# Column sums of a symmetrised adjacency: a VectorE accumulator replaced by TensorE matmuls with a column of ones

**Profile.** How to read it: one execution, slowest core, us unless ns; L and a number is a source line. 1 busy time by engine, 2 the same in 40 slices (tenths; PEclk the granted TensorE clock), 3 DMA queues, 4 the chain that set the end, 5 groups by cost and what they waited for, 6 DMA issues and landing times. The chain is left out here.

```text
span 105.8 us, 1194 instructions; the slowest of 8 cores (102.4 to 105.8 us)
## 1 busy us (share of the span) xinstructions
PE 70.1 (66%) x348; PEld 57.5 (54%) x348; DVE 69.7 (66%) x143; ACT 54.7 (52%) x135; POOL 41.7 (39%) x50
## 2 busy tenths in 40 slices
PE   0003174179985279749977798999799999996000
PEld 0001162168864177637654676788588888895000
DVE  0006473684961655499897999999888541099980
ACT  4002037337383049174573945876656532678970
POOL 7000362853954645833415055224322230017760
PEclk9999999999999955795999999999999999999975
DMA  2999999998989999998899999999910000000045
GB/s 39 266 209 253 315 348 276 311 366 259 273 261 312 301 323 300 288 326 217 299 244 315 319 326 278 318 290 323 346 70 0 0 0 0 6 0 0 19 180 198
DMA packets 6054, 23.21 MB, mean 219 GB/s; under 512 B 672, under 2 KB 1312, under 8 KB 4896
## 3 DMA queue, kind: packets, MB, share of 16 engines
q1 hardware_dynamic: 6048, 23.14, 70.8%
HBM read 22.09 MB, written 1.05 MB: 219 GB/s over the span
## 5 line engine op out<-in xcount | busy, mean ns | idle before, releaser
L583 PE MATMUL psum<-S_hi,xh 128*128 128x512 f32 (+1 forms) x80 | 32.0, 400 | 4.3 <-DVE xl L414 4.0
L257 POOL TENSOR_TENSOR d<-degree,mhalf 128x1 f32<-128x1 f32 x16 | 16.1, 1006 | 37.3 <-DVE degree L469 25.7
L583 PE MATMUL psum<-S_lo,xh 128*128 128x512 f32 (+1 forms) x80 | 29.6, 370 | 0.0
L583 PE MATMUL psum<-S_hi,xl 128*128 128x512 f32 (+1 forms) x80 | 29.4, 368 | 0.0
L583 PEld LDWEIGHTS psum<-S_hi,xh 128*128 128x128 f32 x80 | 16.3, 204 | 7.7 <-DVE xl L414 5.7
L553 PE MATMUL psum<-ident,far_sum 128*128 128x128 f32 x48 | 10.5, 380 | 12.1 <-DVE far_sum L436 12.1
L321 ACT ACTIVATE xh<-X,d 128x512 fp32r<-128x512 f32 x16 | 11.5, 722 | 13.1 <-issue 8.1
L583 PEld LDWEIGHTS psum<-S_lo,xh 128*128 128x128 f32 x80 | 16.4, 205 | 2.0
L583 PEld LDWEIGHTS psum<-S_hi,xl 128*128 128x128 f32 x80 | 16.2, 202 | 2.4
L553 PEld LDWEIGHTS psum<-ident,far_sum 128*128 128x128 f32 x48 | 7.9, 195 | 14.4 <-DVE far_sum L436 14.2
L350 ACT ACTIVATE psum<-psum 128x512 f32<-128x512 f32 x12 | 7.0, 583 | 14.8 <-PE psum L553 14.8
(11 more groups left out here) (43 smaller groups left out, 76.3 us busy)
## 6 DMA issues: line engine op xcount, KB each, us to landing
shells<-in_adj SPq DMA_DIRECT2D x5, 1536.0 KB, 12.6
X<-in_x SPq DMA_DIRECT2D x16, 256.0 KB, 11.6
shells<-in_adj SPq DMA_DIRECT2D x1, 1408.0 KB, 18.2
shells<-in_adj SPq DMA_DIRECT2D x1, 1280.0 KB, 13.3
shells<-in_adj SPq DMA_DIRECT2D x1, 1152.0 KB, 8.4
shells<-in_adj SPq DMA_DIRECT2D x2, 512.0 KB, 8.8
shells<-in_adj SPq DMA_DIRECT2D x1, 1024.0 KB, 11.7
shells<-in_adj SPq DMA_DIRECT2D x1, 896.0 KB, 10.5
```

Source lines behind the costliest of these rows:

```text
L257: pool.tensor_tensor(d[:, k:k + 1], degree[:, k:k + 1], mhalf[:, 0:1], ALU.pow).then_inc(d_ready, 1)
L583: last = pe.matmul(Y[u], xs[:, m % XRING, b * F:(b + 1) * F], S[:, m, t0 * P:t1 * P], start=(m == 0 and i == 0), stop=(m == T - 1 and i == 2))
```

**Timings so far.**

| | us |
|---|---|
| median of 3 runs (lowest, highest) | 107.59 (107.04, 108.42) |
| the profiled execution's own time | 107.58 |
| its span on the slowest core (all 8: 102.4 to 105.8) | 105.8 |
| PE busy / weight loads | 70.1 / 57.5 |
| DVE busy | 69.7 |
| ACT busy | 54.7 |
| GpSimd busy | 41.7 |

**Computes.**

```
A = relu((adj + adj.T) * 0.5)                  # 2048 x 2048
D = A.sum(axis=1);  d = D ** -0.5              # 0 where D is 0
L = I - d[:, None] * A * d[None, :]
out = layernorm(x + relu(L @ (x @ W)))         # x: 8 x 2048 x 128, float32
```

**Patch.** V and DVE's adds onto it go. A tile `tiny` of a tiny constant is multiplied by 16 columns of ones once, which seeds column 0 to 15 of one PSUM bank. Then, for every far shell k, PE multiplies each tile (k, j), j > k, by one column of ones and accumulates into column j of that bank: 11 + 10 + ... + 1 = 66 matmuls where there were 11. The bank is used by nothing else, and the five pieces Z of the end move to other banks. The ring's transfers wait for these matmuls.

```diff
-        V0 = OWN + 1
-        V = sb("V", [P, (T - V0) * P])
+        tiny = sb("tiny", [P, P])
...
-        ones = sb("ones", [P, 1])
+        ones = sb("ones", [P, T])
...
-        col_ps = [bank[5], bank[7]]
+        col_ps = bank[5]
-        Z = [bank[5], bank[6], bank[7], bank[0], bank[1]]
+        Z = [bank[6], bank[7], bank[0], bank[1], bank[2]]
...
-                        sp.wait_ge(v_ready, old - OWN + 1)
+                        sp.wait_ge(col_ready, old - OWN + 1)
...
-            pool.memset(V[:, :], TINY / P).then_inc(consts, 1)
+            pool.memset(tiny[:, :], TINY / P).then_inc(consts, 1)
...
-                        dve.tensor_scalar(total, col_ps[k % 2][:, k:k + 1], row_part[:, k, 0:1], row_part[:, k, 1:2],
+                        dve.tensor_scalar(total, col_ps[:, k:k + 1], row_part[:, k, 0:1], row_part[:, k, 1:2],
...
-            def column_adds(k):
-                if k < T - 1:
-                    dve.wait_ge(relu_done, k - OWN + 1)
-                    if k > OWN:
-                        dve.wait_ge(v_ready, k - OWN)
-                    beyond = V[:, (k + 1 - V0) * P:]
-                    dve.tensor_tensor(beyond, beyond, tiles(k, k, k + 1, False, T - k - 1), ALU.add)\
-                       .then_inc(v_ready, 1)
...
-                    column_adds(k)
...
+            def column_seed():
+                pe.wait_ge(far_summed, FB * OWN)
+                pe.matmul(col_ps[:, 0:T], tiny[:, :], ones[:, :], start=True, stop=False, skip_group_check=True)
+
             def column_sums(k):
-                pe.wait_ge(far_summed, FB * OWN)
-                if k > OWN + 2:
-                    pe.wait_ge(degree_ready, k - 1)
-                pe.wait_ge(v_ready, k - OWN)
-                pe.matmul(col_ps[k % 2][:, k:k + 1], V[:, cols(k - V0)], ones[:, :], start=True, stop=True)\
-                  .then_inc(col_ready, 1)
+                pe.wait_ge(relu_done, k - OWN + 1)
+                pe.wait_ge(degree_ready, k + 1)
+                for j in range(k + 1, T):
+                    last = pe.matmul(col_ps[:, j:j + 1], tiles(k, k, j, False), ones[:, 0:1], start=False,
+                                     stop=(k == T - 2), skip_group_check=True)
+                last.then_inc(col_ready, 1)
...
+                if k == OWN:
+                    column_seed()
                 if LATE - 1 <= k < T - 1:
-                    column_sums(k + 1)
+                    column_sums(k)
                 if 1 <= k <= T - LAST:
-                    all_products(k - 1, k + 1 if OWN <= k < LATE - 1 else None)
+                    all_products(k - 1, k if OWN <= k < LATE - 1 else None)
```

More of the change, by code:

```diff
@@ L173, in gnn_resnorm @@
         d_neg_ready = sem("d_neg_ready")
-        v_ready = sem("v_ready")
         xh_ready = sem("xh_ready")
@@ L335, in _ @@
             act.wait_ge(consts, N_CONSTS)
-            act.activation(scratch[:, :], ones[:, :], ACT.Relu).then_inc(table_loaded, 1)
+            act.activation(scratch[:, :], ones[:, 0:1], ACT.Relu).then_inc(table_loaded, 1)
             for k in range(T):
```

**Outcome.** Run time went up by 11.0%.

| | before | after |
|---|---|---|
| median, us | 107.31 (4 runs) | 118.89 (4 runs) |
| lowest to highest, us | 106.70 to 108.42 | 117.86 to 119.66 |
| ratio, 95% interval | | 1.110 (1.097 to 1.122) |
| the profiled execution, us | 107.58 | 119.15 |
| its span on the slowest core, us | 105.8 | 117.4 |

The change costs 10 to 11%.

The account below looks back on a forecast made before the run. TensorE's total work after 46 us was taken to set the end: added column matmuls (11.3 to 13.3 us) less 3.7 us of gaps, about 8.7 us, made 107.6 + 8.7 = 116.3 us, 8 times in 10 between 112.5 and 119.5 us.

Parts of the forecast that it names:

- TensorE sets the end, and VectorE's 10.4 us of adds are worth little: After 46 us, TensorE's total work sets the end; removing VectorE's 11 adds onto V gains only the TensorE gaps they cause.
- never idle between 47 and 75 us: VectorE, where the change acts: claimed to have no idle time in that stretch, while TensorE now and then waits for xl.
- The price of a column matmul, taken as 0.20 to 0.23 us: On TensorE, each of 66 pairs of passes was priced by its two weight loads, adding 11.3 to 13.3 us net.
- The 0.17 us that it took off for each of the 11 old ones: On TensorE, the 11 old column matmuls were credited at 0.17 us each, 1.9 us in all.
- the delay of 0.14 us read for one: On TensorE, an old pair pushed the next product back by about 0.14 us beyond its normal spacing of 0.12 us.
- TensorE's gaps that come back when VectorE's adds go, 3.7 us: TensorE's waits for xl (4.3 us, 2.0 us of it unrelated) and for V (1.8 us): some 3.7 us can come back.
- The sum: Whole kernel: 13.3 - 3.7 = 9.6 us, or 7.6 us at 0.20 us a matmul; about 8.7 us slower, 116.3 us.
- The strongest way to the other side: On TensorE, one-column passes cost only 0.07 us each and gaps of 5 to 6 us close: about 109.5 us; within 2%, 0.07.

**Why the prediction held its range, and where its sum was off.**

The main cause of the slowdown is TensorE's load. The change replaces 11 column matmuls by 66, each of them two passes with two loads of a 128x128 tile. Put alone into the old kernel, with VectorE's accumulator and all old waits kept, 55 extra column matmuls made it 117.5 us against 106.3 us, a ratio of 1.109; the whole change has 1.110 and, on a second chip, 1.099. Part of it, about 4 us, is TensorE's granted clock, which stayed at or fell to its low level among these matmuls: the same loads with 128 columns streamed in place of one took 112.3 us against 116.5 us.

- **TensorE sets the end, and VectorE's 10.4 us of adds are worth little: right.** Taking away the adds alone brought 1.6 us (104.7 us against 106.3 us). For most of their length TensorE had other work. One reading under this step was not exact: VectorE was said to be never idle between 47 and 75 us, and it was busy for 26.9 of these 28.0 us on the slowest core.
- **The price of a column matmul, taken as 0.20 to 0.23 us: right at the full clock, at the low end.** There a pass took 0.105 us in the trace after (1.91 us for 18, 1.46 us for 14), 0.21 us for a pair. 55 of them are 11.6 us, an estimate from these rows, where the sum took 11.3 to 13.3 us. The 0.17 us that it took off for each of the 11 old ones stands in no row; the delay of 0.14 us read for one would make 0.3 us of difference. The Trainium skill, page "TensorE: Matmul & The Clock Gate", section "LDWEIGHTS (loading the stationary operand)", gives the load as its number of columns divided by 1.2, in ns, an estimate of 107 ns for 128 columns; the traces agree at the full clock, where in rows of such passes a load with its pass came every 105 to 112 ns (a load's own record is longer, 192 ns at the median, and overlaps the next). At the low clock it was 204 ns (4.49 us for 22), and there the measurement decides.
- **TensorE's gaps that come back when VectorE's adds go, 3.7 us: too small, and put down to the wrong thing.** (The terms named for it add up to 4.3 - 2.0 + 1.8 = 4.1 us; the idle time that TensorE shows on the slowest core between 47 and 90.3 us is 3.8 us.) With 55 column matmuls at an almost full clock the kernel took 112.3 us, 6.0 us over the kernel before, and 11.6 us of work were in it, or 12.3 us at the 0.112 us of its 128-column passes; so about 5.6 to 6.3 us were absorbed. Most of this needs no removal of the adds. Their removal alone gave 1.6 us, since VectorE then waited for transfers (4.2 to 7.5 us by core, at most 1.6 us in the kernel before) and TensorE behind it. With the adds kept and the extra matmuls in, TensorE had no gap left between 50 and 65 us, on any core. Longer work on TensorE leaves the other engines and the transfers time to be ready, whatever made it wait. A second part is how gaps were counted. The idle time shown before a matmul starts at the modelled end of the one before, not where the next could have started. The timeline of the kernel before (start us, us):

```profile
56.70 0.39 PE L583 MATMUL psum<-S_lo,xh 128*128 128x512 f32 x1
56.92 0.40 PE L583 MATMUL psum<-S_hi,xl 128*128 128x512 f32 x1
57.94 0.35 PE L576 MATMUL psum<-ones,V 128*128 128x1 f32 x2 [0.63 <-DVE V L479]
```

  Starts in a dense run stand 0.23 us apart; here it is 1.02 us, so 0.79 us were lost and 0.63 us are shown. The Trainium skill says on the page "Perfetto Trace Analysis", section "Identifying the Most-Contended Engine", that matmul busy share is not a good measure of how close TensorE is to its limit, since matmuls are pipelined, and recommends the weight loads' share, with the share of the peak arithmetic rate, in its place. The trace agrees: the matmuls show 66% before and 72% after, the loads 54% and 63%, and the second pair moved more.
- **The clock: left out of the sum, and worth about 4 us.** The prediction took full-clock prices throughout. In the kernel before, the clock was low for a while between 35 and 50 us, where TensorE had waited for operands, and was back at 2.4 GHz by 50 us on seven of eight cores. With the column matmuls, it stayed at or fell to 1.2 GHz for stretches up to 65 us (on one core of one run up to 70 us), also on cores where TensorE had no idle time at all in these stretches; there 15 products cost 4.4 us in place of 2.9 us. Streaming 128 columns in each added matmul restored it on every core from 50 us on and took 4.2 us off (ratio 1.056 against 1.096, intervals 1.049 to 1.063 and 1.088 to 1.105; these two ran on different chips, on both of which the kernel before took 106.3 us; from the intervals, the 4.2 us are uncertain by about 1.2 us to either side, an estimate). The rows of the slowest core of the changed kernel give a like price, 5.2 us, an estimate: 4.42 + 4.44 - 2 x 2.90 us for two groups of products and 4.49 - 22 x 0.106 us for one of passes. The Trainium skill, page "TensorE: Matmul & The Clock Gate", section "What's actually happening", says that the clock ratio follows how busy the engine has recently been. The runs agree in that the clock moved when nothing but TensorE's matmuls was changed, but the busy time that the profile shows did not tell it: it was 5.00 of 5.00 us in windows with 0.50 (one column) and with 1.00 (128 columns).
- **The sum.** The missed terms have opposite signs: 1.9 to 2.6 us more absorbed, some 4 us of clock not counted. That is why the forecast of 116.3 us came out near 118.9 us: the engine and its load were right, and the closeness of the number is in part luck. Read off the runs, step by step from the kernel before, it is 106.3 - 1.6 (adds away) + 7.6 (loads and passes, net of what they fill: 112.3 - 104.7) + 4.2 (clock: 116.5 - 112.3) = 116.5 us; this is the same load on constants, and the changed kernel took 116.9 us on the chip of the 128-column run.
- **The strongest way to the other side**, that a pass costs only 0.07 us and the kernel takes about 109.5 us, does not occur: 0.07 us was half the delay seen for a lone pair among products; in rows of pairs a pass took about 0.105 us.
- **What did not matter, as far as these runs can tell:** the later release of the ring of shell tiles that the transfers fill, and the degrees' wait for TensorE's column sums. The DMA engines' share fell to 0.03 between 50 and 55 us on the slowest core and VectorE waited 18.6 us for column sums, but the load alone, on constants and with neither effect, had the same time within the intervals (1.096 against 1.099); up to about 2 us could hide in them.

**What to carry to other kernels.**

Before moving sums or other small work to TensorE, count passes and weight loads, not columns: a one-column float32 matmul on a new 128x128 weight tile took 0.21 us here, more than the 0.16 us that VectorE needed to add a tile (10.4 us for 66), and it came on the engine that set the end. Then look at the granted clock of the stretch that the new work falls into: here an engine that looked fully busy ran at half its clock among the new matmuls, and the products between them paid too. And the idle total read from the matmuls' records was less than what more work could fill (3.8 us shown, 5.6 to 6.3 us absorbed).

**What was not expected of the hardware.**

- More columns, less time: 55 two-pass matmuls of 128 columns in place of one column made the kernel 4.2 us faster (116.5 to 112.3 us), and the granted clock was 1.00 on every core between 50 and 55 us, where it had been 0.50 to 0.84.
- The clock fell from 1.00 to a mean of 0.66 in a window in which TensorE was busy for 5.00 of 5.00 us, as in the one before it (core 0 of the changed kernel, from 50 to 60 us).
- Halving the passes of the added matmuls brought 8.8 us, more than the 5.8 us (55 x 0.106) that they take at the full clock (107.7 us against 116.5 us).
